# GpSimd copies the row numbers of its own gathers in the last stage of a graph network

## The diff under test

GpSimd itself waits for the slot's last use (`R_ready`), copies the row numbers and then gathers; VectorE's copy is taken out of its step. The first four copies, before the loop, stay on VectorE.

```diff
@@ gather_sources(pool)
             with pool.Fori(1, GSUP // ROW_SLOTS) as k:
                 for j in range(ROW_SLOTS):
+                    pool.wait_ge(s["R_ready"], (k - 1) * ROW_SLOTS + j + 1)
+                    c.fence(pool)
+                    pool.tensor_copy(idx[:, j, 0, :], src_i[:, bass.ds((k * ROW_SLOTS + j) * SUP, SUP)]).then_inc(s["idx_ready"], 1)
                     gather(pool, k, j)
@@ supertile(k, j, last=False)
                 classes(k, j)
                 high(k, j)
-                if not last:
-                    indices(k + 1, j)
                 if ahead(2):
                     turned(*ahead(2))
```

## What the kernel has to compute

```python
h = (x_flat @ W_gat).reshape(M, HEADS, NUM_EXPERTS)         # 4 heads, 4 experts
src = jnp.concatenate([edge_index[0], loops])               # 65536 edges
dst = jnp.concatenate([edge_index[1], loops])
e = jax.nn.leaky_relu(a_src[src] + a_dst[dst], negative_slope=0.2)
ee = jnp.exp(e - e_max[dst])
denom = jax.ops.segment_sum(ee, dst, num_segments=M)
msg = h[src] * (ee / (denom[dst] + 1e-16))[:, :, None]
agg = jax.ops.segment_sum(msg, dst, num_segments=M)         # then top 2 of 4 experts per node
for ei in range(NUM_EXPERTS):
    hh = jax.nn.gelu(x @ W1[ei] + b1[ei], approximate=False)
    out = out + g[..., None] * (hh @ W2[ei] + b2[ei])
```

## The kernel as it stood

| | us |
|---|---|
| median of 3 runs | 4370.16 (4364.79 to 4371.02) |
| profiled execution | 4365.3 |
| its span | 4363.5 |
| TensorE busy | 3838.4 (88%) |
| VectorE busy | 2983.7 (68%) |
| ScalarE busy | 2113.2 (48%) |
| GpSimd busy | 2153.2 (49%) |

### Its profile

How to read it: one execution, slowest core, us unless ns; L and a number is a source line. 1 busy time by engine, 2 the same in 40 slices (tenths; PEclk the granted TensorE clock), 3 DMA queues, 4 the chain that set the end, 5 groups by cost and what they waited for, 6 DMA issues and landing times. The chain is left out here.

```text
span 4363.5 us, 88009 instructions
## 1 busy us (share of the span) xinstructions
PE 3838.4 (88%) x23733; PEld 3447.4 (79%) x23733; DVE 2983.7 (68%) x7006; ACT 2113.2 (48%) x4811; POOL 2153.2 (49%) x2102
## 2 busy tenths in 40 slices
PE   7899999999999996997999777777777699999993
PEld 6799999999999986996887666666667588888883
DVE  7799999999999988555333223233331498989998
ACT  3566666666666644775222000000000399989981
POOL 0455555555555531000000777777777187777881
PEclk9999999999999997998999556666665599999996
DMA  4566666666666630002444333333333123233225
GB/s 133 147 177 176 175 179 175 177 178 175 177 178 176 176 107 18 19 14 88 150 150 149 106 105 105 105 104 105 105 104 105 45 63 74 68 74 73 59 49 125
DMA packets 226996, 509.07 MB, mean 117 GB/s; under 512 B 51805, under 2 KB 94299, under 8 KB 220426
## 3 DMA queue, kind: packets, MB, share of 16 engines
q0 software_dynamic: 116736, 313.66, 25.8%
q1 hardware_dynamic: 106389, 187.30, 15.3%
q10 hardware_dynamic: 3679, 5.79, 0.4%
HBM read 434.08 MB, written 72.49 MB: 116 GB/s over the span
## 5 line engine op out<-in xcount | busy, mean ns | idle before, releaser
L685 POOL DMA_INDIRECT big<-table,e_idx x784 | 747.2, 953 | 891.4 <-DVE e_idx L721 652.9
L356 POOL DMA_INDIRECT big<-table,e_idx x784 | 767.9, 979 | 818.9 <-DVE e_idx L460 352.9
L703 PE MATMUL psum<-e_near_hot,big 128*128 128x64 f32 x3136 | 609.1, 375 | 272.1 <-issue 199.2
L703 PEld LDWEIGHTS psum<-e_near_hot,big 128*128 128x128 f32 x3136 | 586.8, 286 | 305.7 <-issue 237.2
L2184 POOL DMA_INDIRECT g_S<-gsrc,g_idx x512 | 620.1, 1211 | 212.1 <-issue 135.0
L435 ACT ACTIVATE e_hT_hi<-psum 128x256 fp32r<-128x256 f32 x784 | 300.7, 384 | 553.0 <-PE psum L375 553.0
L468 DVE TENSOR_TENSOR big<-psum,big 128x512 f32<-128x512 f32 x784 | 539.1, 688 | 36.8 <-PE psum L375 26.8
L748 DVE TENSOR_TENSOR big<-big,psum 128x128 f32 x196 | 56.5, 288 | 662.1 <-PE psum L703 574.1
L386 PE MATMUL psum<-e_w_hi,e_hT_hi 128*128 128x256 f32 x1568 | 506.8, 323 | 0.3 <-ACT psum L420 0.3
L386 PE MATMUL psum<-e_w_hi,e_hT_lo 128*128 128x256 f32 x1568 | 442.0, 282 | 0.0
L386 PE MATMUL psum<-e_w_lo,e_hT_hi 128*128 128x256 f32 x1568 | 438.9, 280 | 0.0
(11 more groups left out here) (397 smaller groups left out, 9055.5 us busy)
## 6 DMA issues: line engine op xcount, KB each, us to landing
big<-in_attr_t SPq DMA_DIRECT2D x392, 128.0 KB
g_rest<-gpart SPq DMA_DIRECT2D x128, 256.0 KB
big<-table,e_idx POOLq DMA_INDIRECT x1568, 2.9
table<-C SPq DMA_DIRECT2D x26, 896.0 KB
table<-n_rows SPq DMA_DIRECT2D x24, 896.0 KB
experts<-g_region SPq DMA_DIRECT2D x15, 560.0 KB
g_S<-gsrc,g_idx POOLq DMA_INDIRECT x512
table<-big SPq DMA_DIRECT2D x25, 224.0 KB
```

The costliest lines, as they stand in the source:

```text
L356: pool.indirect_dma_start(G[:, j % 2, q, :], None, table, bass.IndirectOffsetOnAxis(idx[:, j, q:q + 1], 0)).then_inc(s[f"G_in{j % 2}{q}"], 16)
L685: pool.indirect_dma_start(G[:, j % n, q, :], None, c.table1, bass.IndirectOffsetOnAxis(idx[:, j, q:q + 1], 0)).then_inc(s[f"G_in{j % n}"], 16)
L703: last = pe.matmul(acc[:, b, :], G[:, j % n, q, b * 128:(b + 1) * 128], onehot[:, q, :], start=q == 0 and (b == 0 or s is sems[1]), stop=q ...
```

## Timing with the edit

Slower: a run takes 1.7% more time than it did.

| | before, us | after, us |
|---|---|---|
| median of 8 runs each | 4369.01 (4364.79 to 4371.02) | 4445.27 (4435.83 to 4449.31) |
| profiled execution | 4365.3 | 4438.84 |
| its span | 4363.5 | 4437.1 |

The ratio is 1.0172, with an interval of 1.0161 to 1.0183: 76 us slower.

The account below looks back on a forecast made before the run. The prediction took no engine alone as the bound of the last stage, with TensorE 96% busy in 6.32 us per step. About 4 us gained and about 2 us lost made net 2 us gained: 4368 us, range 4354 to 4392.

Parts of the forecast that it names:

- VectorE's copy is hardly on the path: Last stage, VectorE: its copy takes at most 25 us; earlier by 0.20 us per step, VectorE mostly waits longer for ScalarE.
- The 4 us counted as gained: Last stage: a sixth of the copies' 25 us, gained where ScalarE waits for VectorE's weights and in the last steps.
- GpSimd needs 5.89 us of its 6.32 per step, so 0.43 us are left: Last stage, GpSimd: 4.85 us of gathers and 1.04 us of gaps that wait for nothing, per step.
- The copy and its wait add 0.3 to 0.8 us: Last stage, GpSimd: time added per step between two sets of gathers, estimated from gaps, bringing GpSimd close to 6.3 us.
- About 2 us lost on GpSimd, net 2 us gained, 4368 us: Last stage: rows fetched three steps ahead hide a small lag; within 0.2% had chance 0.52.
- The way to the other side named beside it: Copy adds 0.8 us, GpSimd falls behind by 46 us, slots hide about 15; slower by over 0.2% had chance 0.28.
- the wait for the slot's last use: Rival in the experiments: this wait, now on GpSimd, costs the time; without copies 4425 to 4450 us; no chance given.
- The shorter step of VectorE: Rival in the experiments: it shifts gathers against VectorE's other work; with VectorE as before, 4370 to 4390 us; no chance given.

## Afterwards

### Why the prediction was wrong

The forecast was 4368 us, in a range of 4354 to 4392; the kernel took 4445.27. The main cause, shown: GpSimd, which issues the gathers, got 0.78 us more per step, where it had 0.29 us to spare, and became the bound of the last stage. The forecast had sized both terms wrong, the added time at about 0.4 and the room at 0.43 us. GpSimd's copies ran from 3481.9 to 4341.4 us in the changed kernel, 6.99 us per step; VectorE's ran from 3481.2 to 4263.6 us, 6.36 per step. The difference over 123 steps is 77 us, and 76 us is what the kernel lost (4369.01 to 4445.27). Most of the added time is no work: the wait between GpSimd's copy and the first gather that reads its result is 0.79 us, where the usual gap between gathers is 0.30; the copy itself is 0.29. With the same 124 copies on GpSimd, but each made one step ahead, so that no gather follows the copy it needs, the kernel took 4363.41 us against 4363.65 for the kernel before beside it (ratio 1.0002, 0.9993 to 1.0012).

Point by point:

- VectorE's copy is hardly on the path. Right. With the copies taken from both engines the kernel took 4364.3 us, a ratio of 1.0000 (0.9990 to 1.0009). The 4 us counted as gained didn't show. VectorE's wait for ScalarE's exponential grew from 31.0 to 44.3 us instead.
- GpSimd needs 5.89 us of its 6.32 per step, so 0.43 us are left. This step failed. It took gathers (4.85) and gaps that wait for nothing (1.04), and counted all of the 51.8 us of waits for VectorE's copy as room. But each such gap holds the 0.30 us that a gather needs behind the one before in any case. Four gathers of 1.217 us and four gaps of 0.30 us are 6.07 us; against the 6.36 us of a step that leaves 0.29 us. Of the gathers' time 1.09 us per step is not their own: nearly every step has one that is held until VectorE's spread over classes has ended. With the spread cut to half of the classes in the changed kernel the gathers took 98.5 us less, and one run took 4359.32 us.
- The copy and its wait add 0.3 to 0.8 us. This term was mis-sized too, and by more. The true figure is the upper end: 0.29 of copy, and 0.79 of wait in place of 0.30, in sum 0.78 us. The profile before had the lag: a gather followed the end of VectorE's copy by 0.81 us, and the changed kernel shows the same lag (0.79) behind GpSimd's own copy. The forecast put GpSimd "close to 6.3 us", that is about 0.4 us added, in the lower half of its own range, where GpSimd came out just even. Of the copy's 0.29 us, 0.20 is its usual length; most of the rest is 8 copies that were held under the spread, for 9.3 us in all.
- About 2 us lost on GpSimd, net 2 us gained, 4368 us. The range of the added time crosses the bound: below it added time cost nothing (the copy one step ahead), above it it was paid in every step. The cost is 124 x (added - room), less what the slots hide, and the measured terms give 124 x (0.78 - 0.29) = 61 us. The rest of the 77 us is 4 x 0.014 x 124 = 7 us of longer gathers (1.231 against 1.217) and 9 us by which gaps were longer than 0.30 us.
- The way to the other side named beside it (GpSimd at 6.69 us per step, 4400 us) had the right mechanism and too small a size: GpSimd's step became 6.97 us. Its 4400 us lay outside the range given, too. It counted on the rows fetched ahead, in the slots, to hide 15 us. GpSimd did lose its lead inside the stage (13.2 us from a step's last gather to the use of its rows before, 2.8 us in the changed kernel, medians), but by the last step the lead was 7.6 against 10.5 us, so only about 3 us were hidden.

Rivals that fell: the wait for the slot's last use costs nothing on GpSimd, since the run without copies kept it and was no slower (in the changed kernel that wait is at most 1.5 us in all). The shorter step of VectorE is not the cause either. With VectorE's program untouched and only the wait, a copy and the wait for it added on GpSimd, the kernel took 4459.1 us, ratio 1.0222 (1.0205 to 1.0239).

### What to carry to other kernels

An engine at 77% busy can have no room: count for each step the gaps that it needs in any case, also those inside its waits, and compare that sum with the step. In this kernel a producer and its consumer on one engine put the whole lag of the handover (here 0.79 us for a copy of 0.2 to 0.3) into that engine's time; with the result made one step ahead, no more than the producer's own time was left. Where a forecast straddles such a bound, don't average over it: give the likeliest value of each term and say on which side of the bound their difference lies.

### What the runs showed of the hardware

**A gather begun under VectorE's spread is held to the spread's end.** Over the last stage of the kernel before, 122 gathers of 500 began while the 1.82 us spread (two inputs in SBUF) ran, and all 122 were held, by 1.09 us on average, 132.9 us in all; everything else that exceeds 0.944 us per gather sums to 4 us. The held ones ended 0.81 to 0.92 us behind the spread's end, 0.82 in the middle. Of 81 gathers that began under the product with one input in PSUM (0.98 us) and 95 under the one-input reduction (0.99 us), none was. With the spread halved to 0.98 us the held time under it fell to 36.7 us and the mean gather from 1.231 to 1.033 us. In the changed kernel 117 of 119 were held; the other two began within 0.01 us of the spread's start. GpSimd's copies are held as well: 8 of the changed kernel's 124 began under the spread, and all 8 took 0.96 to 1.66 us and ended 0.04 to 0.05 us behind its end, while 71 that began under the product or the reduction took 0.19 to 0.21 us. The Trainium skill, page "SBUF — State Buffer", section "Who interferes with whom", states that a VectorE instruction with two SBUF inputs contends with a GpSimd instruction that reads SBUF, and that one with at most one SBUF input, outside the 2-port modes, doesn't. The trace agrees on both, with these numbers. The same section of the Trainium skill reports that `tensor_tensor` did not stall a DMA issued from GpSimd, and infers why; for these gathers, whose row numbers lie in SBUF, the 122 of 122 say otherwise, and the measurement decides.

One of the copies held, in the changed kernel (the spread ends at 3503.37, the copy at 3503.41):

```profile
3501.56 1.81 DVE L2572 TENSOR_TENSOR g_spread<-g_at_class,g_parts 128x1600 fp32r<-128x1600 f32 x1
3502.23 1.18 POOL L2493 COPY g_idx<-g_src_i 128x4 int32 x1
```

**The handover from a copy to a gather costs about 0.8 us, on one engine as between two.** The gather came 0.81 us behind VectorE's copy, 0.79 us behind GpSimd's own, and mostly 0.16 us (in 92 of 124 steps) behind a copy that it didn't depend on. Between gathers the gap is 0.30 us.

**A 128 x 4 copy of integers took 0.20 us on GpSimd and 0.17 us on VectorE** (medians, 198 and 166 ns). On GpSimd the mean was 293 ns and the longest 1657 ns, for the most part by the 8 copies held under the spread.
